# A QR pivot row spread over 64 partitions by a transfer instead of a one-hot matmul and a copy

**Trace summary.** How to read it: one execution, slowest core, us unless ns; L and a number is a source line. 1 busy time by engine, 2 the same in 40 slices (tenths; PEclk the granted TensorE clock), 3 DMA queues, 4 the chain that set the end, 5 groups by cost and what they waited for, 6 DMA issues and landing times.

```text
span 709.4 us, 14656 instructions
## 1 busy us (share of the span) xinstructions
PE 653.9 (92%) x4880; PEld 501.0 (71%) x4880; DVE 437.7 (62%) x1453; ACT 279.4 (39%) x582; POOL 122.2 (17%) x192
## 2 busy tenths in 40 slices
PE   4987979999989999999999999999899999969997
PEld 3426756788678767886788668867886689648854
DVE  3415854488778745884488638876885388563154
ACT  2312134254634632545154624373445243713211
POOL 0000000032123201320033103221231022121200
PEclk9989555699999957995599659999896599985899
DMA  8943200230131102201130113012301130230002
GB/s 213 265 121 99 75 3 1 55 97 3 52 106 43 52 0 65 84 18 34 50 100 1 51 39 85 26 52 60 89 1 51 33 86 17 65 106 1 0 34 101
DMA packets 34224, 43.19 MB, mean 61 GB/s; under 512 B 4979, under 2 KB 27267, under 8 KB 33875
## 3 DMA queue, kind: packets, MB, share of 16 engines
q1 hardware_dynamic: 34034, 42.73, 21.1%
q10 hardware_dynamic: 160, 0.08, 0.0%
HBM read 19.11 MB, written 4.52 MB: 33 GB/s over the span
## 4 chain that ended last, share of the span: by engine, by line
PE 47%; issue 27%; POOL 11%; DVE 7%; DMA 4%; ACT 2%; SPq 1%; POOLq 0%; DVEq 0%; ACTq 0%
PE bank L328 45%; POOL g_lo L941 6%; DMA gates<-in_b_gate 2%; POOL small L926 2%; PE bank L455 2%; POOL xb L936 1%; POOL rstd L920 1%; ACT probs L813 1%; DMA wskew<-in_w_skew 1%; DVE xb L1219 1%; DVE gated L1217 1%; DMA k_st<-qk_lo 1%; SPq L198 1%; DVE PT L1075 0%; POOL gb L932 0%
## 5 line engine op out<-in xcount | busy, mean ns | idle before, releaser
L1189 DVE TENSOR_REDUCE rowmax<-bank 128x2 f32<-128x512 f32 x128 | 85.3, 687 | 11.5 <-PE bank L328 9.2
L926 POOL TENSOR_TENSOR small<-small,power 64x1 f32<-64x1 f32 x64 | 34.7, 542 | 325.6 <-ACT products L801 325.6
L941 POOL TENSOR_TENSOR g_lo<-g,g_hi 128x256 fp32r<-128x256 f32 x72 | 54.1, 752 | 154.6 <-ACT g_hi L849 154.6
L846 ACT ACTIVATE g<-bank,bfc 128x256 f32<-128x256 f32 x72 | 34.2, 475 | 103.5 <-PE bank L328 102.5
L328 PE MATMUL bank<-h_hi,wfc_hi 96*128 96x256 f32 x216 | 67.5, 312 | 6.2 <-DVE h_lo L1171 6.1
L813 ACT ACTIVATE probs<-bank 128x1024 f32<-128x1024 f32 x64 | 63.0, 1018 | 16.6 <-PE bank L328 16.6
L328 PEld LDWEIGHTS bank<-q_st,k_st 74*128 74x128 f32 x256 | 43.9, 243 | 34.0 <-ACT probs L813 15.0
L328 PE MATMUL bank<-q_st,k_st 74*128 74x256 f32 x256 | 57.4, 364 | 8.4 <-ACT probs L813 7.1
L328 PE MATMUL bank<-h_hi,wfc_lo 96*128 96x256 f32 x216 | 63.4, 294 | 0.0
L328 PE MATMUL bank<-h_lo,wfc_hi 96*128 96x256 f32 x216 | 63.2, 293 | 0.0
L328 PE MATMUL bank<-k_st,q_st 72*128 72x256 f32 x256 | 57.5, 317 | 3.4 <-DMA k_st<-qk_lo 2.7
(11 more groups left out here) (185 smaller groups left out, 1418.8 us busy)
## 6 DMA issues: line engine op xcount, KB each, us to landing
wskew<-in_w_skew SPq DMA_DIRECT2D x10, 288.0 KB, 3.9
q_st<-qk_hi SPq DMA_DIRECT2D x32, 90.0 KB
q_st<-qk_lo SPq DMA_DIRECT2D x32, 90.0 KB
k_st<-qk_hi SPq DMA_DIRECT2D x32, 90.0 KB
k_st<-qk_lo SPq DMA_DIRECT2D x32, 90.0 KB
raw_fc<-in_w_fc SPq DMA_DIRECT2D x2, 1296.0 KB, 19.6
xa<-in_x SPq DMA_DIRECT2D x8, 288.0 KB, 2.9
xb<-in_x SPq DMA_DIRECT2D x8, 288.0 KB, 3.0
```

What stands on the lines that cost most here:

```text
L846: act.activation(g32[:, j % NG, :], bank[:, 2 + j % 2, 0:N], ACT.Gelu_apprx_tanh, bias=bfc1[:, j:j + 1]).then_inc(S["gelu_out"], 1)
L926: pool.tensor_tensor(small[:, 0:1], small[:, 1:2], power[0:R, 1:2], ALU.pow).then_inc(S["root_out"], 1)
L941: pool.tensor_tensor(g_lo[:, j % NG, :], g32[:, j % NG, :], g_hi[:, j % NG, :].bitcast(f32), ALU.subtract).then_inc(S["glo_out"], 1)
L1189: dve.tensor_reduce(rowmax[:, :, h], bank[:, 4 + h % 2, :].rearrange("p (t m) -> p t m", t=NT), AX.X, ALU.max).then_inc(S["max_out"], 1)
```

**Starting point.**

| what | value |
|---|---|
| median of 3 runs | 703.85 us (691.53 to 709.01) |
| span of the profiled execution | 709.4 us |
| its own time | not listed apart from its span |
| TensorE busy | 653.9 us, 92% |
| VectorE busy | 437.7 us, 62% |
| ScalarE busy | 279.4 us, 39% |
| GpSimd busy | 122.2 us, 17% |
| chain that ended last | PE 47%, issue 27%, POOL 11%, DVE 7%, DMA 4%, ACT 2% |

**Reference program.**

```python
ada = silu(t_emb) @ w_ada + b_ada           # shifts, scales and gates of each sample
x = x + gate_a * _attn(_modulate(_ln(x), shift_a, scale_a), w_qkv, b_qkv, w_proj, b_proj)   # 16 heads
h = _modulate(_ln(x), shift_f, scale_f)
x = x + gate_f * (gelu(h @ w_fc1 + b_fc1) @ w_fc2 + b_fc2)
...
U, _ = jnp.linalg.qr(P)                     # P is 288 x 64, the same for all samples
R = expm(A(cond))                           # A skew-symmetric, 64 x 64
z = einsum('btn,nd->btd', x, U)
x_rot = x + einsum('btd,nd->btn', z @ R - z, U)
```

**Modification.** The one-hot column, the pivot's matmul, its PSUM waits and ScalarE's copy are gone. SyncE issues a transfer within on-chip memory that reads one row of `PT` and writes it to the 64 partitions of `u_j`; ScalarE's norm and VectorE's `qr_first` wait for its landing. SyncE's loop over the middle steps is written out in full.

```diff
+            def pivot_row(n, k):
+                j = n * QR_STEPS + k
+                at_least(sp, S["pivot_out"], j)
+                sp.dma_start(u_j[:], PT[j:j + 1, :].unsqueeze(1).to_broadcast([1, R, D])).then_inc(S["u_in"], 16)
...
-            def stack(n):
+            def stack(n, pivots=()):
                 at_least(sp, S["st_pe"], n * 8)
                 for i in range(6):
...
+                    for at, row_n, k in pivots:
+                        if at == i:
+                            pivot_row(row_n, k)
...
             def step(i, last_attention):
-                stack(i + 1)
+                n = i + 1
+                stack(n, ((1, i, 7), (3, n, 0)))
                 if not last_attention:
                     next_xa(i + 2)
-                negmax(i + 1)
+                for k in range(1, 4):
+                    pivot_row(n, k)
+                negmax(n)
+                pivot_row(n, 4)
                 x3_to_scratch(i)
-                next_xb(i + 1)
-
-            with sp.Fori(0, B - 2) as i:
+                next_xb(n)
+                pivot_row(n, 5)
+                pivot_row(n, 6)
+
+            for i in range(B - 2):
                 step(i, False)
...
 TensorE
-            def qr(n, k, bk):
-                pe.wait_ge(S["pivot_out"], n * QR_STEPS + (k + 1))
-                mm(bank[0:R, bk, 0:D], e_j[:].to_broadcast([KP, R]), PT[:], True, True).then_inc(S["row_pe"], 1)
...
 ScalarE
-            def pivot_row(n, k, bk):
-                act.wait_ge(S["row_pe"], n * QR_STEPS + (k + 1))
-                act.activation(u_j[:], bank[0:R, bk, 0:D], ACT.Copy).then_inc(S["u_out"], 1)
-                act.wait_ge(S["u_out"], n * QR_STEPS + (k + 1))
+            def pivot_norm(n, k):
+                act.wait_ge(S["u_in"], 16 * (n * QR_STEPS + (k + 1)))
                 act.activation(products[:, 0, :], u_j[:], ACT.Square,
                                accum_out=small[:, 1:2]).then_inc(S["norm_out"], 1)
...
 VectorE
             def qr_first(n, k):
-                dve.wait_ge(S["u_out"], n * QR_STEPS + (k + 1))
+                dve.wait_ge(S["u_in"], 16 * (n * QR_STEPS + (k + 1)))
...
-                dve.tensor_copy(e_j[:], ident[0:KP, bass.ds(n * QR_STEPS + (k + 1), 1)])
```

More of the change, by code:

```diff
@@ L100, in build @@
         below = sb("below", [R, R])
-        e_j = sb("e_j", [KP, 1])
         u_j, products = sb("u_j", [R, D]), sb("products", [R, 2, D])
@@ L176, in build @@
         link setup_done skew_pe v_copied xt_zero xt_in skew_out exp_pe exp_out keep_out passed passed_pe passed_pool
-        pivot_out row_pe u_out norm_out root_out qr_link fac_pe fac_out
+        pivot_out u_in norm_out root_out qr_link fac_pe fac_out
         xa_in xb_in x3_stored gate_in
@@ L297, in next_xb @@
                 sp.dma_start(xb[:], t["x"][n]).then_inc(S["xb_in"], 16)
+            sp.wait_ge(S["consts"], 16 * N_CONSTS)
+            pivot_row(0, 0)
             stack(0)
             next_xa(1)
+            for k in range(1, 4):
+                pivot_row(0, k)
             negmax(0)
+            for k in range(4, 7):
+                pivot_row(0, k)
             def step(i, last_attention):
-                stack(i + 1)
+                n = i + 1
+                stack(n, ((1, i, 7), (3, n, 0)))
                 if not last_attention:
                     next_xa(i + 2)
-                negmax(i + 1)
+                for k in range(1, 4):
+                    pivot_row(n, k)
+                negmax(n)
+                pivot_row(n, 4)
                 x3_to_scratch(i)
-                next_xb(i + 1)
-            with sp.Fori(0, B - 2) as i:
+                next_xb(n)
+                pivot_row(n, 5)
+                pivot_row(n, 6)
+            for i in range(B - 2):
                 step(i, False)
             step(B - 2, True)
+            pivot_row(B - 1, 7)
             sp.wait_ge(S["st_pe"], B * 8)
@@ L404, in square @@
                 per_sample(6, Q4 * R, X, XT).then_inc(S["exp_pe"], 1)
-            def qr(n, k, bk):
-                pe.wait_ge(S["pivot_out"], n * QR_STEPS + (k + 1))
-                mm(bank[0:R, bk, 0:D], e_j[:].to_broadcast([KP, R]), PT[:], True, True).then_inc(S["row_pe"], 1)
-            def row_used(n, k):
-                pe.wait_ge(S["u_out"], n * QR_STEPS + k)
             def factor(k):
@@ L502, in max_transpose @@
                 pe.wait_ge(S["max_out"], (n + 1) * H)
-                row_used(n, 4)
                 for tt in range(NT):
@@ L530, in pv @@
                     pe.wait_ge(S["nm_out"], n + 1)
-                if g == 1:
-                    row_used(n, 6)
                 if g >= 2:
@@ L594, in attention @@
                 pe.wait_ge(S["nm_out"], n + 1)
-                qr(n, 4, 7)
                 for i in range(4):
@@ L601, in attention @@
                     t1(n + 1)
-                qr(n, 5, 7)
                 scores(n, 5)
@@ L609, in attention @@
                 sums(n, 1)
[L610 to L616, removed]
                 pv(n, 2)
@@ L632, in step @@
                 qk(n, 1)
-                pe.wait_ge(S["nrm_out"], n * HG)
-                qr(i, 7, 7)
-                row_used(i, 7)
                 proj(i)
@@ L640, in step @@
                 qk(n, 3)
-                qr(n, 0, 7)
                 qk(n, 4)
@@ L664, in step @@
                         max_scores(n, h)
-                    if j in (1, 3, 5):
-                        qr(n, 1 + j // 2, 7)
                     if j in (2, 4, 6):
@@ L692, in _ @@
             qk(0, 1)
-            qr(0, 0, 7)
             for k in range(2, 6):
@@ L703, in _ @@
                 exp_round(k)
-                if k in (3, 5, 7):
-                    qr(0, k // 2, 7)
                 for h in FIRST_MAX_HEADS[k]:
@@ L714, in _ @@
             spread(n, 3)
-            pe.wait_ge(S["nrm_out"], B * HG)
-            qr(n, 7, 7)
-            row_used(n, 7)
             proj(n)
@@ L823, in attention @@
             def attention(n, last_attention):
-                pivot_row(n, 4, 7)
+                pivot_norm(n, 4)
                 for i in range(4):
@@ L828, in attention @@
                 exp(n, 4)
-                pivot_row(n, 5, 7)
+                pivot_norm(n, 5)
                 exp(n, 5)
@@ L835, in attention @@
                 exp(n, 7)
-                pivot_row(n, 6, 1)
+                pivot_norm(n, 6)
                 o_copy(n, 2)
@@ L850, in gelu @@
                     if following is not None and j in (1, 3, 5):
-                        pivot_row(following, 1 + j // 2, 7)
+                        pivot_norm(following, 1 + j // 2)
             def step(i, last_attention):
@@ L855, in step @@
                 qk(n, range(2))
-                pivot_row(i, 7, 7)
+                pivot_norm(i, 7)
                 qk(n, range(2, 4))
-                pivot_row(n, 0, 7)
+                pivot_norm(n, 0)
                 qk(n, range(4, 6))
@@ L882, in _ @@
             qk(0, range(2))
-            pivot_row(0, 0, 7)
+            pivot_norm(0, 0)
             qk(0, range(2, 6))
             for k in range(1, 4):
-                pivot_row(0, k, 7)
+                pivot_norm(0, k)
             attention(0, False)
@@ L890, in _ @@
             step(B - 2, True)
-            pivot_row(B - 1, 7, 7)
+            pivot_norm(B - 1, 7)
             h2(B - 1)
@@ L1082, in reflectors @@
             def reflectors():
-                dve.wait_ge(S["pivot_out"], R + 1)
+                dve.wait_ge(S["pivot_out"], R)
                 link(dve.tensor_copy(UhT, PT[0:R, :]))
@@ L1318, in _ @@
             dve.wait_ge(S["pool_set"], 1)
-            dve.tensor_copy(e_j[:], ident[0:KP, 0:1]).then_inc(S["pivot_out"], 1)
             split_low(raw_fc2, wfc2_hi, wfc2_lo, "hi_fc2", "split_out")
```

**Outcome.** The kernel now needs 24.6% more time.

The changed kernel took 867.62 us (median of 4 runs, 866.59 to 868.88), where the kernel before took 706.43 us in the runs beside it (691.53 to 721.61): a ratio of 1.246, 95% interval 1.235 to 1.257. Runs over 1.5% above the fastest of their kernel count as slow: the ratios with an interval are formed without them, so they differ a little from the ratios of the medians, and the traces of before and of the kernel without a transfer are of such slow runs. The profiled execution took 866.94 us, with a span of 865.1 us.

The account below looks back on a forecast made before the run. Bounds by turns: TensorE's queue in feed-forward and attention, serial VectorE work at the handover. Some 10 us later less 4.6 us gained, about 5.5 us a step, 39 us in seven steps: 743 us, range 718 to 768.

Parts of the forecast that it names:

- the landing: At each pivot's transfer: landing like the small transfer's 2.1 us, taken together with the 0.6 us issue as 2.1 to 2.7 us.
- The handover: From attention to feed-forward: pivots 7 and 0 queue behind stacking transfers, VectorE's order passes it on, `h` starts some 10 us later.
- the gain of 4.6 us a step: Where TensorE binds: removing the matmul pair frees 0.93 us at five of a step's eight pivots, 4.6 us a step.
- The other side: At both handover waits: TensorE's remaining projections and value product cover them, only the removal counts, 672 us; faster by over 2%: 0.06.

**Why the prediction was wrong.**

Forecast was a kernel slower by some 39 us, at 743 us with a range up to 768; measured were 867.62 us. The direction and the place of the largest cost were right, the size was not.

**The main cause.** The transfer's wait makes the kernel slow: with the transfer left out (ScalarE copies a fixed tile in its place) and everything else of the change kept, the kernel took 674.53 us, 193 us less. The wait has two parts. Two of the eight transfers of a step, those of pivots 7 and 0 in the handover, stand behind eight stacking transfers each, and issuing them earlier alone gave 776.62 us. And a transfer that reads one partition 64 times lands in 4.2 us; reading 64 partitions instead (of another tile, so that the factor is not that of `P`) landed in 2.1 us and alone gave 765.52 us. Both together gave 698.56 us, beside 699.0 us of the kernel before.

**The step that failed: the landing.** The forecast took the landing from the small transfer of the row maxima, 2.1 us, which reads 16 partitions. The row spread from one partition took 4.2 us. With 64 partitions read and the landing so back at 2.1 us, the kernel took 765.52 us, inside the forecast's range: this term makes 102 of the 125 us that the forecast missed. The handover between attention and feed-forward then came to 25.7 us where it had been 15.7: just the 10 us that had been forecast (the forecast's own times, 293.5 less 282.6, give 10.9). With the real landing it came to 28.8, that is 13.1 more. The real landing also cost 3.4 us a step in the feed-forward and 6.0 in the attention, the latter partly by a lower granted clock (0.77 against 0.85 in the steps looked at).

The Trainium skill, in SBUF — State Buffer, section "Door 1: The DMA port swizzle", says that a transfer's rate goes by how many of the memory's ports its partitions reach, with about 27.2 GB/s for each port. By that figure 72 KB through the one port of a single partition would take 2.7 us, an estimate from that page. The runs agree on the rate: 36,864 bytes more from one partition took 1.3 us more, about 28 GB/s. That it is the port and not something else about a single partition is not shown: few partitions on one port were not compared with as many on several.

**The second step that failed: the gain of 4.6 us a step.** The forecast credited five pivots with 0.93 us of TensorE each, and gave the transfers of the feed-forward and the attention no cost. Whether the removal was over-sized is not clear: without any transfer the kernel was 24 us faster than before by the medians and 30 by the fastest run of each, where 32 had been forecast. The cost of those transfers is what was left out. In the feed-forward TensorE stopped being the bound: in the steps looked at it idled for 5.4 of 33.6 us, where it had idled for 1.2 of 28.3, while ScalarE and VectorE stood waiting for pivots 1 to 3, the three of that stretch. On average the stretch grew from 28.3 to 33.5 us instead of shrinking. Even with a landing of 2.1 us it was 30.1. The forecast looked at TensorE's own queue there, and not at the norm that ScalarE has to do ahead of the next GELU, nor at VectorE's own waits, 4.1 us a step.

**The handover.** This held: a transfer's place behind the stacking delays VectorE, VectorE's order carries the delay to the residual, and the second pivot adds its own. VectorE waited 8.8 and 7.1 us, and both waits were gone when the two transfers were issued earlier.

**The other side.** The forecast's strongest opposing case was that TensorE's remaining work would cover the waits. It did not: in the handover looked at TensorE was busy for 14.7 of 29.0 us, where before it had been busy throughout.

**What stays open.** 24 us remain between the kernel with both parts changed and the one without a transfer. VectorE's waits for pivot 1, the first of the feed-forward, add up to 23.6 us in the seven steps there; that they are the cause was not tested. TensorE's granted clock also changed, from 1.00 to 0.80 in the feed-forward of the steps looked at, behind a handover in which TensorE idled for half the time. That stretch grew by 5.3 us, of which TensorE idled 4.3 and was busy 1.0 with 250 matmuls instead of 269, so most of it is waiting; the exact share of the clock was not separated.

**What to carry to other kernels.**

Before a small broadcast is moved from an idle-looking engine to a transfer, look for what stands ahead of it in the issuing queue and for what stands behind its consumer on each engine; work executed in order passes the wait on. Price the landing by a transfer with the same kind of source: a row read many times from one partition landed in 4.2 us where the same bytes from 64 partitions took 2.1. Freed time on the busiest engine (24 to 30 us here) counts only if the engine remains the bound after the change.

**What the runs showed of the hardware.**

Reading one partition was the surprise: 72 KB from it landed in 4.2 us, 36 KB in 2.9, and 72 KB from 64 partitions in 2.1.

The kernel before has no steady clock in its attention. The same stretch of two steps in one execution, with the columns above:

```profile
173.00:194.60 21.60, 19.64 (x215) 14.09 (x214) 15.49 (x65) 15.10 (x29) 3.50 (x6) 1.00 0.15 44
```

The step shown with the result had the same 215 matmuls in 31.1 us at a granted clock of 0.62, and this one took 21.6 us at 1.00. Such stretches may be why the runs of before spread from 687 to 728 us, while those of after stayed within 2.3 us. What decides the granted clock there was not tried.
